# A position table in row pairs, biases in row tiles and norms by image in a four-block kernel on eight cores

**Profiler page.** The page is one execution under the profiler, slowest core; times in us unless marked ns, Lnnn a source line. Parts: engine busy times, 40 slices in busy tenths (PEclk is TensorE's granted clock), DMA queues, the critical chain, the costliest instruction groups (busy, mean ns, idle before and its releaser), DMA issues.

```text
span 173.3 us, 3294 instructions; the slowest of 8 cores (170.1 to 173.3 us)
## 1 busy us (share of the span) xinstructions
PE 157.9 (91%) x1306; PEld 101.9 (59%) x1306; DVE 122.3 (71%) x306; ACT 99.3 (57%) x210; POOL 19.5 (11%) x41
## 2 busy tenths in 40 slices
PE   6796989899489999999999998899999988999983
PEld 2474757455469788865555543355554536768942
DVE  0974359998959997965279996599999972300482
ACT  2854357946013324344269995799999956320350
POOL 3639000320500020000000000000000001500000
PEclk9999699999969999999999999999999999999999
DMA  5514388400000000000000000000000000000001
GB/s 142 110 18 57 100 215 247 171 0 6 4 0 0 0 0 0 4 0 0 4 2 0 0 4 0 0 0 4 2 0 4 0 0 2 0 4 0 0 0 61
DMA packets 2851, 5.01 MB, mean 29 GB/s; under 512 B 1426, under 2 KB 2132, under 8 KB 2708
## 3 DMA queue, kind: packets, MB, share of 16 engines
q1 hardware_dynamic: 2064, 4.24, 8.7%
q10 hardware_dynamic: 772, 0.56, 1.5%
HBM read 4.48 MB, written 0.32 MB: 28 GB/s over the span
## 4 chain that ended last, share of the span: by engine, by line
PE 70%; DVE 15%; ACT 5%; DMA 4%; issue 3%; ACTq 1%; DVEq 0%
PE PB L1131 18%; PE PB L1122 14%; PE PB L1098 7%; PE PB L1240 5%; PE PB L994 4%; DVE conv L773 3%; PE PB L943 3%; DMA bias_rows<-postab 2%; DMA early_pack<-in_early 2%; PE PB L1110 2%; DVE prob L743 2%; DVE x2p L763 2%; PE PB L1092 2%; PE PB L1163 2%; PE PB L1282 1%
## 5 line engine op out<-in xcount | busy, mean ns | idle before, releaser
L836 DVE TENSOR_SCALAR prob<-t,adder_pack 128x512 f32<-128x512 f32 (+1 forms) x86 | 33.0, 470 | 0.1
L1131 PE MATMUL PB<-products,adder_pack 128*32 128x512 f32 x104 | 30.6, 604 | 0.4 <-ACT products L551 0.4
L1131 PE MATMUL PB<-prob,adder_pack 128*32 128x512 f32 x152 | 30.6, 597 | 0.0
L551 ACT ACTIVATE products<-PB,n3a 128x512 f32<-128x512 f32 x52 | 30.2, 896 | 0.5 <-DVE t L876 0.5
L1122 PE MATMUL PB<-prob,adder_pack 128*32 128x512 f32 (+1 forms) x110 | 20.7, 561 | 0.0
L1122 PE MATMUL PB<-products,adder_pack 128*32 128x512 f32 (+1 forms) x66 | 19.2, 554 | 0.0
L551 ACT ACTIVATE products<-t2p,n2a 128x512 f32<-128x512 f32 x27 | 16.8, 714 | 2.7 <-DVE t2p L867 2.7
L836 DVE TENSOR_SCALAR prob<-t2p,adder_pack 128x512 f32<-128x512 f32 x45 | 17.9, 490 | 0.1
L1098 PE MATMUL PB<-x2p,ffw 128*128 128x256 f32 x72 | 17.1, 382 | 0.0
L1131 PEld LDWEIGHTS PB<-prob,adder_pack 128*32 128x32 f32 x152 | 13.1, 108 | 5.7 <-DVE prob L836 1.4
L932 PE MATMUL PB<-zeros 128*128 128x512 bf16 x47 | 13.6, 421 | 1.3 <-POOL zeros L357 1.3
(11 more groups left out here) (262 smaller groups left out, 262.9 us busy)
## 6 DMA issues: line engine op xcount, KB each, us to landing
ffw<-in_dw SPq DMA_DIRECT2D x1, 1152.0 KB, 11.8
late_pack<-in_late SPq DMA_DIRECT2D x1, 864.0 KB, 14.4
ffn_pack<-in_ffn SPq DMA_DIRECT2D x1, 594.0 KB, 5.4
adder_pack<-in_adder SPq DMA_DIRECT2D x1, 407.5 KB, 12.6
attn_pack<-in_attn SPq DMA_DIRECT2D x1, 386.0 KB, 7.1
bias_rows<-in_mask ACTq DMA_DIRECT2D x1, 320.0 KB, 6.5
x_raw<-in_x SPq DMA_DIRECT2D x2, 128.0 KB, 3.5
out<-result SPq DMA_DIRECT2D x2, 128.0 KB, 1.7
```

Of the source, the lines that this page charges most:

```text
L551: act.activation(slot[:, 0:PX] if len(src.shape) == 2 else slot, src, ACT.Abs, bias=bias, scale=0.5).then_inc(unit_act, 1)
L836: dve.tensor_scalar(slot[:, 0:PX] if len(src.shape) == 2 and src.shape[-1] == PX else slot, src, w, None, ALU.max).then_inc(unit_dve, 1)
L1131: ins = mm(PB[P1 * j:P1 * j + P1, 3], sel32[:, P1 - 1 - u % P1:2 * P1 - 1 - u % P1], slot, start=False, stop=False, tile_position=(0, P1 * ...
```

**Starting point.**

| | before |
|---|---|
| median of 3 runs | 175.19 us (175.01 to 176.17) |
| profiled execution, its own time | 175.32 us |
| its span, slowest core | 173.3 us |
| PE (TensorE) busy | 157.9 us (91%) |
| DVE (VectorE) busy | 122.3 us (71%) |
| ACT (ScalarE) busy | 99.3 us (57%) |
| POOL (GpSimd) busy | 19.5 us (11%) |
| chain that ended last | PE 70%, DVE 15%, ACT 5%, DMA 4%, issue 3% |

**Task.**

```python
x = x + dwconv3x3(x, lpu_w)                        # "local" step
w = windows(roll(x, (-4, -4)), 8)                  # 4 windows of 64 positions per image
q, k, v = split(w @ qkv_w.T)                       # 16 heads of 8
q, k = q / max(norm(q), 1e-12), k / max(norm(k), 1e-12)
t = relu6-gated mlp(225 x 2 table, cpb_w1) @ cpb_w2.T     # 225 x 16 heads
bias = 16 * sigmoid(t[rpi])                        # 16 x 64 x 64
attn = softmax(scale * q @ k.T + bias + mask, axis=heads) # over the heads
o = unroll((attn @ v) @ out_w.T)
x = rs1 * x + layernorm(o) * gamma1 + beta1        # "first norm"
h = pw1 @ x
h = square(relu(h + dwconv3x3(h, dw_w)))           # 512 channels = 4 chunks of 128
x = rs2 * x + layernorm(pw2 @ h) * gamma2 + beta2  # "second norm"
```

**Patch.** The table is expanded by ScalarE and GpSimd, multiplied eight times with 120 rows each, and kept with 120 partitions; it comes back in two transfers of 2 KB rows. The biases are pairs of 64-row matmuls, and the mask is a bf16 matmul of its own. The images swap engines in the local step. Norms, their square roots and reciprocals go image by image, and `values` moves behind the first scores. `fuse(0)` waits for image 0's scores and `fuse(1)` for image 0's sums; GpSimd adds the centre taps. The first norm of image 0 stands ahead of image 1's probabilities. Dense taps of the first chunk stand around `attend(1, 1)`, and two taps of the second one ahead of image 1's pointwise matmuls. Batch-norm constants, halved weights, the mixer and one weight product move into the adder layers. The core of the diff:

```diff
-DENSE_CUTS, DEPTH_CUTS = (4, 6), (5, 7)
-NORM2_CUTS, SHIFT_CUT = (4, 7), 5
+DENSE_CUTS, HIDDEN_CUT, DEPTH_CUTS = (4, 6), 2, (3, 5)
+NORM2_CUTS, LATE_CUTS, SHIFT_CUT = (4, 7), (6, 8), 5
-BIASES_FIRST = 3
+SPANS_ACT = 5
...
 # table and biases
-            return eng.dma_start(posraw[y * WS:y * WS + WS, :]..., postab[:, :, (WS - 1 - y) * WS:(WS - 1 - y) * WS + WT])
+            rows_of = bass.AP(base.tensor, base.offset, [[n, WS], [SIDE * n, WS], [1, WS * n]])
+            return eng.dma_start(pos_rows[WT * half:WT * half + WT].rearrange("k y h x -> k (y h x)"), rows_of)
...
-                    mm(PB[0:NH, 3, 0:CPB], cw2, gate[:, :], start=True, stop=True).then_inc(tab_pe, 1)
+            for x in range(WS):
+                ...
+                ins = mm(PB[0:WS * SIDE, 3, 0:NH * WS]..., spans[:, x].rearrange("p k r -> p (k r)"), cw2, ...)
...
-            def biases(b, r):
+            def biases(b, some):
                 for p in range(2):
-                    mm(bank(b, r)[:, 256 * p:256 * p + 256], bias_keys[:, p], posraw[:, 256 * r:256 * r + 256], ...)
+                    for r in some:
+                        lo = WT * (r % 2)
+                        mm(bank(b, r)[:, 256 * p:256 * p + 256]..., pos_keys[lo:lo + WT, :],
+                           pos_rows[lo:lo + WT, :, HG * (r // 2):HG * (r // 2) + HG, :]..., tile_position=(lo, 0), ...)
+                for p in range(2):
+                    for r in some:
+                        mm(bank(b, r)[:, 256 * p:256 * p + 256], mask_keys[:, p], mask_rows[:, 256 * r:256 * r + 256], ...)
...
 # TensorE, up to the second scores (after)
+            biases(0, (0, 1))
+            spread_norms(0)
+            queries_keys(1)
+            biases(0, (2, 3))
+            head_norms(1)
             score(0)
-            for r in range(0, BIASES_FIRST):
-                biases(1, r)
+            spread_norms(1)
+            values()
+            pe.wait_ge(vbd_act, 2 * B)
+            biases(1, (0, 1))
             less_maximum(0)
-            for r in range(BIASES_FIRST, RG):
-                biases(1, r)
+            pe.wait_ge(kn_dve, 2)
+            biases(1, (2, 3))
             score(1)
...
 # GpSimd
-            pool.wait_ge(centre_act, len(DENSE[0]))
-            pool.wait_ge(sums_dve, 1)
-            fuse(0)
-            pool.wait_ge(prob_dve, 2 * B)
-            fuse(1)
+            pool.wait_ge(score_pe, 1)
+            fuse(0)
+            centre(1)
+            pool.wait_ge(sums_dve, 1)
+            fuse(1)
...
 # ScalarE ahead of the exponentials
-            values(0)
-            values(1)
             act.activation(junk, junk, ACT.Exp)
-            half_masks(0)
+            values(0)
+            values(1)
             half_masks(1)
             residual(0)
             residual(1)
...
 # VectorE
             maximum(0, 0)
             maximum(0, 1)
-            exponents()
+            normalise(1)
             row_sums(0)
...
+            norm1(0)
             probabilities(1, range(0, 1))
-            norm1(0)
+            norm1_end(0)
             probabilities(1, range(1, 2))
-            norm1_end(0)
             reorder(1)
...
-            depthwise(1, range(0, NORM2_CUTS[0]))
+            depthwise(1, range(0, LATE_CUTS[0]))
+            exponents()
             signs()
-            batch_norms()
             halves()
...
             first_units(0)
+            batch_norms()
             first_sums(0)
...
             first_units(1)
+            halves_second()
             first_sums(1)
+            mixer()
             edges(1)
+            halves_third()
...
 # TensorE, dense taps
             hidden(0)
-            keep_warm(0, 1)
+            dense(0, 0, range(0, 1))
+            attend(1, 1)
+            dense(0, 0, range(1, DENSE_CUTS[0]))
             project(1)
-            dense(0, 0, range(0, DENSE_CUTS[0]))
+            dense(0, 0, range(*DENSE_CUTS))
             variance(1, 0, lsq_act, var_pe)
-            dense(0, 0, range(*DENSE_CUTS))
+            dense(0, 0, range(DENSE_CUTS[1], TAPS))
             spread(1, 0, rec1_dve, rep1_pe)
-            dense(0, 0, range(DENSE_CUTS[1], TAPS))
+            dense(0, 1, range(0, HIDDEN_CUT))
             hidden(1)
-            dense(0, 1, range(TAPS))
+            dense(0, 1, range(HIDDEN_CUT, TAPS))
```

More of the change, by code:

```diff
@@ L183, in build @@
         head_sums = products[:].rearrange("p b t y x -> p b (t y x)")[:, :, 0:4 * PX].rearrange("p b (s n) -> p b s n", s=2)
+        spans = products[:].rearrange("p b t y x -> p (b t y x)")[:, 2 * PAIR + NH * WT:2 * PAIR + NH * WT + WS * SIDE * WS].rearrange("p (x k r) -> p x k r", x=WS, r=SIDE)
+        mask_raw = products[:].rearrange("p b t y x -> p (b t y x)")[0:C - WT, 0:2 * PAIR + NH * WT]
         h2 = sb("h2", [C, HC, B, PX])
@@ L332, in _ @@
         def _(sp):
-            for b in range(B):
+            for b in reversed(range(B)):
                 sp.dma_start(x_raw[:, b], dram["x"][b]).then_inc(x_in[b], 16)
@@ L337, in _ @@
             sp.wait_ge(tab_act, 1)
[L338 removed]
+            sp.dma_start(postab.rearrange("s p n -> p s n"), ptab[:, :].rearrange("p (s n) -> p s n", s=2)).then_inc(tab_out, 16)
             sp.wait_ge(tab_out, 16)
[L340 to L342 removed]
+            spread_table(sp, 0).then_inc(pos_in, 16)
+            sp.wait_ge(pos_in, 32)
+            taps_of = dram["dw"].rearrange("(m n) -> m n", m=len(DENSE[0]))
+            sp.dma_start(ffw[:, 0].rearrange("p t o -> p (t o)"), taps_of[0].partition_broadcast(C)).then_inc(dw_in[0], 16)
             sp.dma_start(tiles["ffn"][:, :], dram["ffn"]).then_inc(ffn_in, 16)
[L344 removed]
+            sp.dma_start(ffw[:, 1].rearrange("p t o -> p (t o)"), taps_of[1].partition_broadcast(C)).then_inc(dw_in[1], 16)
             for name, s in (("adder", adder_in), ("late", late_in)):
@@ L361, in _ @@
             pool.memset(mean_w, 1.0 / C).then_inc(zeroed, 1)
+            pool.memset(mask_b[:, :], 0.0).then_inc(zeroed, 1)
+            for t in (seltz, x2p, x4p):
+                pool.memset(t[:], 0.0).then_inc(zeroed, 1)
             pool.wait_ge(early_in, 16)
-            pool.tensor_copy(ident_b[:, :], ident).then_inc(ident_pool, 1)
-            pool.tensor_scalar(bias_keys[0:WT].rearrange("k p (w i) -> k (p w) i", w=2), ident[0:WT, 0:WT].unsqueeze(1).to_broadcast([WT, 4, WT]), 16.0, None, ALU.mult).then_inc(ident_pool, 1)
-            pool.wait_ge(gate_dve, 1)
-            pool.memset(vbd[:], 0.0).then_inc(zeroed, 1)
+            pool.tensor_copy(ident_b[:, :], ident).then_inc(pad_pool, 1)
+            pool.wait_ge(x_in[0], 16)
+            pool.wait_ge(zeroed, 1)
+            pool.tensor_copy(inside(xp, 0), rows(x_raw[:, 0])).then_inc(pad_pool, 1)
+            pool.wait_ge(pad_pool, 2)
+            pool.wait_ge(gate_dve, 1)
+            expand(pool.tensor_copy, SPANS_ACT, WS).then_inc(spans_pool, 1)
+            for t in (vbd, hid, a1x, t2p):
+                pool.memset(t[:], 0.0).then_inc(zeroed, 1)
+            pool.wait_ge(mask_in, 16)
+            pool.wait_ge(zeroed, 14)
+            pool.tensor_copy(mask_b[0:C - WT, :], mask_raw).then_inc(mask_pool, 1)
+            pool.wait_ge(mask_pool, 1)
             for b in range(B):
                 if b == 0:
+                    pool.wait_ge(x1_dve, 1)
+                else:
                     pool.wait_ge(x1_act, 2)
-                else:
-                    pool.wait_ge(x1_dve, 1)
                 for p in range(2):
@@ L419, in _ @@
                 act.activation(diag[:, t], ident, ACT.Copy, scale=col("lpu", t)).then_inc(diag_act, 1)
-            act.wait_ge(x_in[0], 16)
+            act.wait_ge(x_in[1], 16)
             act.wait_ge(zeroed, 1)
-            act.copy(inside(xp, 0), rows(x_raw[:, 0])).then_inc(pad_act, 1)
+            act.copy(inside(xp, 1), rows(x_raw[:, 1])).then_inc(pad_act, 1)
+            for half in range(2):
+                lo = WT * half
+                act.activation(pos_keys[lo:lo + WT].rearrange("k (w i) -> k w i", w=2), ident[lo:lo + WT, lo:lo + WT][:, ::-1].unsqueeze(1).to_broadcast([WT, 2, WT]), ACT.Copy,
+                               scale=16.0).then_inc(keys_act, 1)
@@ L440, in _, with squares @@
-            act.wait_ge(nrm_pe, B)
-            act.activation(rnorm[:].rearrange("p b n -> p (b n)"), PB[:, 7, 0:B * C], ACT.Sqrt).then_inc(nrm_act, 1)
+            act.wait_ge(tab_out, 16)
+            spread_table(act, 1).then_inc(pos_in, 16)
+            act.wait_ge(zeroed, 8)
+            act.wait_ge(selt_pe, 1)
+            for g in range(GR):
+                act.activation(seltz[P1 * g:P1 * g + P1, g], PB[P1 * g:P1 * g + P1, 6, 0:C], ACT.Copy, scale=0.5).then_inc(selt_act, 1)
+            def squares(b):
+                act.wait_ge(qk_pe, b + 1)
+                act.activation(qk_sq[:, b], PB[:, 4 + 3 * b], ACT.Square).then_inc(sq_act, 1)
@@ L443, in half_masks, with deviations @@
+            def deviations(b):
+                act.wait_ge(nrm_pe, b + 1)
```

(170 more changed lines are left out.)

153 lines of the change are left out of this document (69 added, 84 removed).

**Effect.** The changed kernel takes 183.84 us (183.74 to 183.94), the kernel before 175.12 us over four runs: ratio 1.05, 95% interval 1.0456 to 1.0543. It is slower by 5%, or 8.7 us.

A forecast was written before the change was run, and what follows sets the result against it. The prediction took a chain of small steps over four engines to bound the kernel up to about 45 us, and TensorE from 48 to 77 us. Sum: 175.2 + 0.5 - 3.5 + 0.3 = 172.5 us, range 169.5 to 175.5.

The forecast's parts named there:

- the start: Up to image 0's first exponential: first scores near 22.5 us instead of 25.4, exponential at 29 us, 0.5 us lost.
- The table's eight matmuls: Start: eight full weight loads for 16 columns each, about 3 us against 0.5, with the table near 16 us.
- The biases did get cheaper: Start, behind the table: cheaper biases expected, no size given; image 0's held TensorE for 4.51 us before.
- way to a slower kernel: ScalarE starts the exponentials 3 us late and moved vector work costs 2 us in the adder layer: 176.7 us.
- The middle: Behind the first exponential: fuse moved, first norm earlier, dense taps started earlier; about 3.5 us gained in sum.
- the freed addition: Middle, end of the first norm: 2.62 us beside the second fuse, 0.44 us for image 1's; 2.2 us back.
- the earlier norm: Middle: reciprocal and end of image 0's first norm pass in front of probabilities worth 1.2 us; 1 us gained.
- the fuller TensorE: Middle: dense taps start earlier and fill TensorE while image 1's norm runs; 0.5 to 1 us gained.
- keeps it just in step: Middle: VectorE, with 36 depthwise steps, limits the gain; moving weights and batch-norm work off it lets it keep pace.
- The late part: First adder layer, a chain of waits: the work moved there from VectorE costs 0.3 us.

**Why the prediction was wrong.**

**The main cause.** The whole change took 183.84 us against 175.12. With one wait added, so that the first fuse on GpSimd starts behind image 1's reciprocal norms, it took 178.60 us: 5.2 of the 8.7 us are a collision of that fuse with VectorE's last norm step. On the slowest cores the fuse started 0.07 us ahead of it; the step took 2.62 us for 0.23, TensorE idled 3.08 us and then ran at half its clock (granted 0.50 to 0.59 from 30 to 40 us), and the first exponential came at 39.9 us instead of 35.1 (slowest cores of the two traces). The other large part lies ahead of it: image 0's scores ended at 28.6 us, where the prediction had 22.5.

**What each stage cost, on the slowest cores of the two traces.**

| stretch | before | after | difference |
|---|---|---|---|
| start, to the first exponential | 28.47 | 39.90 | +11.4 |
| from there to the last pointwise matmuls | 45.54 | 41.38 | -4.2 |
| from there to the matmuls with the constants of the third adder layer | 13.57 | 14.29 | +0.7 |
| from there to the end | 85.72 | 86.33 | +0.6 |
| span | 173.3 | 181.9 | +8.6 |

**The failed step: the start.** The prediction put the end of image 0's first scores at 22.5 us (25.4 before) and the first exponential at 29 us, 0.5 us later than before. The scores ended at 28.64 us and the exponential came at 39.90. Of the 10.9 us that it missed by, 6.1 lie ahead of the scores' end and 4.8 behind it. The table's eight matmuls took about 3 us as forecast (3.29), with luck: on the one core of any run where TensorE was at full speed there, they took 1.85 us. The biases did get cheaper (3.5 us for image 0 with its mask, against 5.6). From the scores' end to the exponential the forecast had 6.5 us, for norms, values and masks; the six cores without a collision took 5.6 to 5.8 us, so that part held. Three things failed.

- *The fuse beside the first norms.* The prediction counted what the second fuse gives back by leaving the norm's addition (2.62 against 0.44 us), but never asked what the first fuse would meet in its own new place. Its trigger, the end of image 0's scores, doesn't order it against VectorE's norm step for image 1, which the same change had moved to just there. The maxima themselves run unharmed beside the fuse (2.36 us in either kernel). The Trainium skill's page "SBUF — State Buffer", section "Who interferes with whom", states that `tensor_scalar` can take the port pair that VectorE shares with GpSimd, that a `tensor_reduce` on trn2 never contends, and that the loser blocks for the whole instruction. The trace agrees on both counts: the `tensor_scalar` took 2.62 us and ended 0.08 us behind the fuse, and the two reductions took 2.36 us.
- *The order on VectorE.* The copy of image 1's queries and keys, which waits for their squares, stood ahead of image 0's normalise, and VectorE idled 2.40 us there. With that copy behind it, and the fuse behind the norms, the kernel took 176.23 us: 2.4 us more came back.
- *The speed of TensorE.* The prediction took every matmul of the start at full speed. Behind the table's matmuls two local taps take 2.05 us on all cores of the changed kernel, against about 1 us for as many in the kernel before on the cores where they ran fast (all fourteen records that follow the table took 3.29 us). On three cores of the changed kernel the granted clock shows it, 0.50 to 0.56 from 10 to 15 us. With nine warming matmuls instead of seven, one core kept its taps fast; its scores came 2.6 to 3.4 us ahead of those of the other seven, though the kernel took 183.89 us all the same. So the slow taps cost about 3 us, an estimate from one core. The number of warming matmuls is not what does it; that it is the table's short matmuls stays a guess.

The prediction's way to a slower kernel, 176.7 us by exponentials that start 3 us late behind ScalarE's values, masks and residuals and 2 us in the adder layer, was not what happened. With the two repairs the chain of waits does run through that list (values' copies at 29.28 us, exponentials at 32.81), but the forecast had already charged it; what it costs against the old place of the values was not run.

**The middle: right in size, open in what carries it.** The prediction gave 3.5 us for the freed addition, the earlier norm and the fuller TensorE; the stretch got 4.2 us shorter on the slowest core and 3.4 us on the undisturbed ones (44.8 to 41.4). But in the kernel before, those moves alone gave 0.75% (ratio 0.9925, 0.9858 to 0.9991). There VectorE reached image 0's second norm late and TensorE idled 1.95 us; on five cores the stretch was about 1.6 us shorter, on three the clock fell to half behind the idle time and nothing was left. The prediction said that moving the weights and constants off VectorE "keeps it just in step". The trace bears that out, as 2.8 us of such work stand ahead of that norm; that moving them alone brings the gain back was not run. That the gain needs a late start is not excluded, but with the whole change the stretch is 41.3 to 41.4 us for every start from 31.0 to 40.4 us.

**The late part.** Forecast 0.3 us, found 0.7 us up to the third layer's constants: 0.54 us of it is the last block's weight product, which now stands in TensorE's chain (0.42 and 0.12 us). The batch-norm steps and halved weights, which the prediction charged, lie in waits of VectorE for TensorE. A further 0.6 us up to the end (86.3 against 85.7 us) is no cost of the new order that shows: with the wait added it was 85.6 to 86.0 us on the eight cores.

**What stays open.** After the two repairs the kernel is level with the one before (ratio 1.0015), although its middle is 4 us shorter on the slowest core. Its first exponentials come at 31.0 to 32.7 us on the eight cores, against 26.2 to 28.5 us before, so the start still costs 4.2 us on the slowest: about 1 us because the scores end later (26.48 against 25.43 us), and 3.2 us because norms, values and masks stand between them and the exponentials (6.2 against 3.0 us). The local taps were still slow there on all eight cores. Why TensorE is slow behind the table is open.

**What to carry to other kernels.**

When GpSimd work is moved, list every VectorE instruction that can run during its whole length on any core, not just the one it is placed beside, and wait for the last one that it can hold up. An idle TensorE is paid twice, once for the wait and once for the lower clock behind it, so a stall of 2.4 us cost 5.2 here. Where work is split by image, see that no step of the first image waits behind a step of the second, and where VectorE becomes the limit, count its side work ahead of the step that others wait for: here 2.8 us of it stood ahead of one norm.

**What the runs showed of the hardware.**

- The slowest of eight cores decides, and cores running one program fell in two groups 5 us apart because two events came 0.07 us one way or 0.82 us the other: on core 0, slow scores (2.01 us) put the fuse behind the step and saved the core 5 us.
- The granted clock of a stretch is not enough to judge the early matmuls. On core 6 of the changed kernel it reads 1.00 from 5 to 30 us, while its local taps, from 6 to 19 us, have a median of 634 ns, against 378 ns on core 7 before. On core 0 it reads 0.50 from 10 to 15 us, and two taps take the same 2.05 us as on core 6. The Trainium skill's page "TensorE: Matmul & The Clock Gate", section "Seeing it yourself", says that clock events in a trace have been seen to be unreliable; the durations here agree with that, so the length of like matmuls was read beside the clock.
- After 1.93 to 1.95 us of idle time on TensorE, the same ten instructions took 2.41 us on one core, at a granted clock of 1.00, and 4.50 us on another, at 0.52.
- The lower clock saved some cores: on six of eight the granted clock had fallen before or during the scores (0.66 to 0.69 from 25 to 30 us), and those took 177.0 us at most; the two at 1.00 collided and took 181.7 and 181.9 us.
